# Order of TensorE's work in two attention layers, and at their ends

**Profile.** How to read it: one execution, slowest core, us unless ns; L and a number is a source line. 1 busy time by engine, 2 the same in 40 slices (tenths; PEclk the granted TensorE clock), 3 DMA queues, 4 the chain that set the end, 5 groups by cost and what they waited for, 6 DMA issues and landing times.

```text
span 2506.4 us, 71984 instructions
## 1 busy us (share of the span) xinstructions
PE 2446.5 (98%) x20544; PEld 2295.0 (92%) x20544; DVE 2291.1 (91%) x8795; ACT 1661.3 (66%) x5713; POOL 814.6 (33%) x1516
## 2 busy tenths in 40 slices
PE   8999999999999999999999999999999989999998
PEld 7888999989999999999999989989999979999998
DVE  6998888889998888999999899998989889999998
ACT  6888888884444444555555588877777775555555
POOL 1212112111111111334333345555555542333433
PEclk9999999999999999999999999999999999999999
DMA  6232333234323322543343432222322224334332
GB/s 146 69 84 67 81 84 79 70 77 115 71 61 73 72 66 61 145 101 99 92 103 99 104 104 64 63 63 65 76 70 63 63 63 97 97 91 105 100 90 81
DMA packets 636299, 211.72 MB, mean 84 GB/s; under 512 B 513008, under 2 KB 636144, under 8 KB 636144
## 3 DMA queue, kind: packets, MB, share of 16 engines
q1 hardware_dynamic: 636144, 210.19, 34.4%
HBM read 147.20 MB, written 62.91 MB: 84 GB/s over the span
## 4 chain that ended last, share of the span: by engine, by line
PE 86%; DVE 9%; issue 3%; ACT 1%; POOL 1%; DMA 0%; SPq 0%; DVEq 0%; POOLq 0%; ACTq 0%
PE bank L623 32%; PE bank L421 14%; PE bank L442 8%; PE bank L483 7%; PE bank L605 5%; PE bank L517 4%; PE bank L651 3%; PE bank L457 3%; PE bank L501 3%; PE bank L641 3%; PE bank L642 2%; DVE score L1054 2%; ACT prob L771 1%; PE bank L630 1%; PE bank L511 1%
## 5 line engine op out<-in xcount | busy, mean ns | idle before, releaser
L771 ACT ACTIVATE prob<-score,neg_max 128x128 f32<-128x128 f32 x1536 | 595.9, 393 | 120.2 <-DVE neg_max L1054 120.2
L623 PE MATMUL bank<-w_hi,xT_hi 128*128 128x384 f32 x1728 | 598.0, 346 | 0.0
L623 PE MATMUL bank<-w_hi,xT_lo 128*128 128x384 f32 x1728 | 581.6, 337 | 0.0
L623 PE MATMUL bank<-w_lo,xT_hi 128*128 128x384 f32 x1728 | 581.3, 336 | 0.0
L421 PE MATMUL bank<-xT_hi,w_hi 128*128 128x256 f32 x1152 | 336.8, 292 | 13.2 <-DVE w_lo L944 10.3
L623 PEld LDWEIGHTS bank<-w_lo,xT_hi 128*128 128x128 f32 x1728 | 325.2, 188 | 0.0
L623 PEld LDWEIGHTS bank<-w_hi,xT_hi 128*128 128x128 f32 x1728 | 324.8, 188 | 0.0
L421 PE MATMUL bank<-xT_lo,w_hi 128*128 128x256 f32 x1152 | 324.6, 282 | 0.0
L421 PE MATMUL bank<-xT_hi,w_lo 128*128 128x256 f32 x1152 | 324.6, 282 | 0.0
L623 PEld LDWEIGHTS bank<-w_hi,xT_lo 128*128 128x128 f32 x1728 | 324.3, 188 | 0.0
L771 ACT ACTIVATION_READ_ACCUMULATOR prob<-score,neg_max 128x1 f32 x1536 | 294.8, 192 | 0.0
(11 more groups left out here) (125 smaller groups left out, 6358.0 us busy)
## 6 DMA issues: line engine op xcount, KB each, us to landing
between<-y_out SPq DMA_DIRECT2D x256, 192.0 KB, 1.9
x_in<-between SPq DMA_DIRECT2D x512, 96.0 KB, 2.9
x_res<-between SPq DMA_DIRECT2D x96, 384.0 KB, 3.3
adj_in<-in_adj SPq DMA_DIRECT2D x160, 128.0 KB, 3.0
x_in<-in_x SPq DMA_DIRECT2D x128, 96.0 KB, 3.1
x_res<-in_x SPq DMA_DIRECT2D x32, 384.0 KB, 3.3
out_dram<-y_out SPq DMA_DIRECT2D x64, 192.0 KB, 1.9
w_raw<-in_L_gnn_Wk SPq DMA_DIRECT2D x2, 576.0 KB, 5.6
```

Source lines behind the costliest of these rows:

```text
L623: last = nc.tensor.matmul(dst, xT[a][:, c, g * N:(g + 1) * N], w[b][:, weight, c, :], start=x == 0, stop=x == len(steps) - 1)
L771: last = nc.scalar.activation(prob[g][:, r, m, :], score[g][:, r, m, :], ACT.Exp, bias=neg_max[g][:, hd:hd + 1], scale=-1.0, accum_out=p_s ...
```

**Timings so far.**

- time, median of three runs: 2512.29 us
- profiled execution: time, span: 2508.23 us, 2506.4 us
- granted TensorE clock over the span: 0.996
- PE busy: 2446.5 us (98%)
- DVE busy: 2291.1 us (91%)
- ACT busy: 1661.3 us (66%)
- POOL busy: 814.6 us (33%)
- chain that ended last: PE 86%, DVE 9%, issue 3%, ACT 1%, POOL 1%

**Task.**

```python
x = _layernorm(x + _L0_gnn_ref(x, adj, ...))       # masked attention: q,k,v = x@W+b; softmax(q k + beta*adj, masked) v
x = _layernorm(x + _L1_gnn_ref(x, adj, ...))       # two convolutions:
#   u = softmax(h h^T / sqrt(d)); delta = u * adj; attn = delta / (sum(delta) + 1e-10)
#   ctx = (attn*upper) @ (h Wl + bl) + diag(attn) * (h Ws + bs) + (attn*lower) @ (h Wr + br)
#   relu(layernorm(ctx) * g + beta)
x = _layernorm(x + _L2_gnn_ref(x, adj, adj, ...))  # attention, bias spatial + edge = 2*adj; out @ Wo.T + bo
x = _layernorm(x + _L3_gnn_ref(x, adj, ...))       # one convolution of the same form
```

**Modification.** Five edits. The nine matmuls of a Q or K block run as three high by high, three with the weight's low part, three with the rows' low part, instead of block by block. The first six of the Q products, which need only the rows' high part, are issued ahead in both attentions: in the first at the head of the step as before, now without the wait for the low part, in the second between the scores of the first graph and `mix_heads`. In the first attention ACT's split of a weight block goes from near the end of the step to its head, and DVE's share from the end of the step to before the reciprocals of the second graph. The row products of the first pair of a convolution that follows an attention are issued in the attention's last step, before the scores of the second graph. The low part of the very first rows is made by DVE instead of POOL.

```diff
-                    steps = [(a, b, c) for c in range(C) for a, b in (("hi", "hi"), ("hi", "lo"), ("lo", "hi"))]
+                    steps = [(a, b, c) for a, b in (("hi", "hi"), ("lo", "hi"), ("hi", "lo")) for c in range(C)]
                     for n, (a, b, c) in list(enumerate(steps))[part[0]:part[1]]:
-                        if first and (a, b) == ("hi", "hi"):
-                            await_weight(weight, c)
+                        if first and b == "hi":
+                            pe.wait_ge((w_hi_ready, w_lo_ready)[a == "lo"], blocks_before(ph["p"]) + C * weight + c + 1)
...
-                    ahead = opening and main and ph["masked"]
-                    whole, none, some = (0, 3 * C), (0, 0), 6
-                    if ahead:
+                    whole, none, some = (0, 3 * C), (0, 0), 2 * C
+
+                    def q_of_high():
                         pe.wait_ge(xT_hi_ready, i + 2 + P0)
-                        pe.wait_ge(xT_lo_ready, i + 2 + P0)
                         opening_qk(o, 0, q_in_psum, q_free, start, ((0, some), none, none))
-                    if main and ph["masked"]:
+
+                    if opening and main and ph["masked"]:
+                        q_of_high()
+                    if main:
                         if not is_first(i):
                             weigh_values(I - 1, R0 - 2, o, 1)
                         scores(I, s, 0, is_first(i))
...
+                    if opening and not (main and ph["masked"]):
+                        q_of_high()
+                    if main and not is_first(i):
+                        mix_heads(I - 1, 1)
+                    if opening:
+                        pe.wait_ge(xT_lo_ready, i + 2 + P0)
                         opening_qk(o, 0, q_in_psum, q_free, start, ((some, 3 * C), whole, whole))
...
+                    if is_last(i):
+                        pe.wait_ge(v_ready, 2 * PAIRS * (k + 1))
+                        for g in range(2):
+                            products_of_rows(PHASES[ph["p"] + 1], 0, g)
                     if main:
                         scores(I, s, 1)
...
                 def step(i, s):            # convolution
-                    products_of_rows(i, I, 0)
-                    products_of_rows(i, I, 1)
+                    if not (is_first(i) and before["kind"] == "attention"):
+                        products_of_rows(ph, i, 0)
+                        products_of_rows(ph, i, 1)
...
+                    if main and ph["masked"]:          # ACT, head of the step
+                        split_weights(p + 1, split_here(p + 1, i))
...
-                        split_weights(p + 1, split_here(p + 1, i))
+                        if not ph["masked"]:
+                            split_weights(p + 1, split_here(p + 1, i))
...
+                        prepare(p + 1, i)              # DVE, first attention
                         rcp_of_all(I, 1)
...
                         row_mean(ph, i, 0)
-                        prepare(p + 1, i)
...
             transpose_rows(PHASES[0], 0, 0)
+            rows_low(PHASES[0], 0, 0)                  # DVE
...
-            rows_low(PHASES[0], 0, 0)                  # POOL
```

More of the change, by code:

```diff
@@ L405, in _, with products_of_rows @@
         def _(pe):
+            def products_of_rows(ph, i, g):
+                n = 2 * (i + PAIRS * ph["k"]) + g
+                pe.wait_ge(rows_transposed, i + 1 + PAIRS * ph["p"])
+                hold(pe, dT_ready, n - 1)
+                for c in range(C):
+                    cols = hT[:, c, g * N:(g + 1) * N]
+                    last = nc.tensor.matmul(U_BANKS[g][:, 0:N], cols, cols, start=c == 0, stop=c == C - 1)
+                last.then_inc(u_in_psum, 1)
             def attention(ph):
@@ L597, in convolution @@
                 ring = {("left", 0): 0, ("right", 0): 1, ("self", 0): 2, ("left", 1): 3, ("right", 1): 0, ("self", 1): 1}
[L599 to L606, removed]
                 def project(i, I, s, g, first):
```

**Estimate beforehand.** PE, busy for 98% of the span, was taken to bound the kernel. Second attention 9, first attention 2.5 and phase ends 1 sum to 12.5 us: 2512.3 - 12.5 = 2500 us, range 2495 to 2508.

**Outcome.** Faster: a run takes 0.69% less time than it did.

| | before | after |
|---|---|---|
| time, median of six runs each | 2511.99 us | 2494.56 us |
| spread of the runs | 2506.79 to 2515.33 | 2492.82 to 2495.08 |
| profiled execution: time, span | 2508.23, 2506.4 us | 2494.68, 2492.9 us |

The ratio is 0.9931, with a 95% interval of 0.992 to 0.9941: 17.4 us faster, 15 to 20 us by the interval. The profiled execution of before was one of its faster ones, about 4 us under its median, so the two traces differ by only 13.5 us.

The account below looks back on a forecast made before the run.

Parts of the forecast that it names:

- PE bounds the kernel: Whole kernel: PE is busy for 98% of the span, so what counts is how much of its idle time is filled.
- The six Q products fill the wait for `attT_lo` in the second attention: Second attention, after each pair's scores: the moved products save the whole gap, 31 x 0.35 = 10.9 us; 9 us kept.
- hidden margins of the other engines: Second attention: DVE and ACT seem not to set the pace, but a margin below 0.35 us would not show; 9 us kept.
- Moving the weight blocks in the first attention: First attention: filling DVE's and ACT's idle moments with the blocks returns some 2 to 3 us, entered as 2.5 us.
- The dropped wait for the rows' low part returns nothing: First attention: dropping this wait saves nothing, as PE did not stand at it.
- the start stays: Start of the kernel: it hangs on a load and does not change.
- The early row products: Phase ends: about 1 us gained between attention and projections at one end, nearly nothing at the other, where DVE's normalisation follows.
- The rival: Second attention: scores, softmax and POOL's scaling loop turn 0.35 us into prob-transpose waits; about 2510 us; chance of within 0.2%: 0.16.

**Where the prediction was right, and which steps failed.**

The forecast was 2500 us, 12.5 us less than before; measured were 2494.56 us, 17.4 us less, just outside the range of 2495 to 2508 us. The direction and the main mechanism were right: most of the gain, 11 us when timed alone, is the filled wait for `attT_lo` in the second attention. What failed is the size of two terms of the sum. Of that wait's 10.9 us only 9 were counted, where 12.3 us were won in the trace, and the moved weight blocks were put at 2.5 us, where they returned 5.3 us. The steps one by one:

- **PE bounds the kernel, so filled idle time is what counts.** Right: PE busy 2446.5 us before and 2447.1 us after.
- **The six Q products fill the wait for `attT_lo` in the second attention; full size 31 x 0.35 = 10.9 us, of which 9 us was kept for hidden margins of the other engines.** This is the main cause of the result, and its size was put too low. With this part alone in the kernel before, the time fell by 11 us (2510.19 to 2498.8 us), and the wait, 10.5 us in the 31 steps, was gone; with this part alone taken out of the kernel after, the wait was back with 10.2 us. The 31 steps took 596.0 us instead of 608.4 us: 12.3 us, 0.40 us a step. Two errors: nothing was to be held back, for no other engine stood close behind; and the wait view shows less than the stop costs, because the matmuls before it have modelled ends that cover its first part (5.83 instead of 6.22 us between two sets of scores, where 0.32 us was shown as idle).
- **Moving the weight blocks in the first attention returns 2 to 3 us.** In proportion the term that was furthest off. With this part alone the time fell by 5.3 us (interval 2.8 to 7.8 us). The nine steps with blocks lost 4.2 us, some 0.4 us each, because ACT's block stood ahead of its copies of `prob` and `attT`. In five steps PE waited for the copy of `prob`, 1.5 us in the wait view, a row that the prediction did not use. In the other four, the short delay at `attT` uncovered PE's own issue work, 0.73 us instead of 0.29 us to the next matmul, which no wait row names as ACT's. The centring of the next phase's vectors, 2.7 us on DVE, had made PE wait 1.9 us in one more step; moved alone, it took that step from 18.60 to 17.08 us. The prediction took the 3.5 us of waits for DVE's scores to lie in the steps with blocks; more than half of it was this one step, and the 0.4 us in each of the nine lay elsewhere.
- **The dropped wait for the rows' low part returns nothing, and the start stays.** Wrong by some 0.9 us in the traces; no run isolates it. Before, PE stood idle for 0.99 us ahead of its first Q products of the second pair, until POOL had made `xT_lo` (an instruction of 1.82 us), and the first scores came at 25.14 us. After, these products follow the V products at once and the first scores come at 24.21 us. PE did stand at this wait, once, under the name "issue". The wait is gone in all three traces with this part of the change. The first scores came at 24.21 and 24.23 us in two of them, but at 25.90 us in the third, where the granted clock was at half for a part of the start; the five without it have 25.05 to 25.71 us.
- **The early row products are worth 1 us at the second end and nearly nothing at the first.** Not seen in the time: alone they gave a ratio of 1.0003 (0.9993 to 1.0012). At the second end the traces bear the 1 us out where the granted clock is the same: PE's wait of 1.0 us for the scores is gone, and the end took 26.73 us with the early products against 27.80 and 27.83 us without, all at a granted clock of 0.88. The 27.88 us of the kernel after against 27.83 us before compares a clock of 0.82 with one of 0.88; the kernel after without the early products also had 0.82, and took 28.54 us. What failed is the first end, put at nearly nothing: there the early products cost 0.9 to 1.8 us at the same clock. The next link is DVE's normalisation, as was said: the wait for `delta` grew from 0.39 to 1.85 us, by the 1.50 us that left. What was not foreseen is TensorE's clock. At these ends PE waits a lot and the granted clock falls from 2.4 to 1.2 GHz for a while. Before, that fell on work with waits around it; in the three traces with the early products it fell on twelve transposes that the end hangs on, which took 2.48 to 2.82 us instead of 1.53 us. That the products moved it there is likely and not shown, for with the centring alone moved the transposes took 2.41 us as well. "TensorE: Matmul & The Clock Gate" of the Trainium skill, in its part "The HAM clock gate", gives the array an idle state at 1.2 GHz and a busy one at 2.4 GHz, set by how busy it has been recently. The rows agree on the levels: windows inside such a stretch show a granted clock of 0.50, and outside it 1.00.
- **The rival, a loop of softmax and scaling close behind PE that turns the saved time into a wait of the transposes.** It had no part: in the second attention after, no wait of PE is longer than 0.8 us.

The parts timed alone add up to 11.0 + 5.3 - 0.8 = 15.5 us, with 0.9 us from the start 16.4 us, against 17.4 us measured; each part has an interval of some 2.5 to 4 us either way, so the sum closes within the noise. Had the prediction taken the whole gap (12.3 us), the whole effect of the blocks (5.3 us) and nothing for the ends, it would have said 2494.7 us.

What stays open: the three traces with the early products (the kernel after, the kernel with them alone, and the kernel after with the Q products put back behind `mix_heads`) have the half clock also at the start of the second attention, 870 us later, and none of the five without them has it. From the first transpose of `delta` to the second attention's first scores they took 866.36 to 867.79 us, the others 864.70 to 865.54 us. Why was not tried, and the timed medians do not show it beyond their intervals.

**What to carry to other kernels.**

Here a short wait of the bounding engine that returned in every step was worth its full length, and somewhat more than the wait view said; independent work of that engine that was ready earlier filled it without moving anything else. Measure such a gap from start to start against the gap-free case, not by the idle time in the brackets. Read every wait row of the bounding engine, the small ones too: the 1.5 us for ACT's copy of `prob` pointed at a loss that the moved blocks took away. A small job on a helper engine belongs where that engine waits anyway, not ahead of the copy that the bounding engine stands for. One step of the second attention takes 21.25 us among those of 19.17 us (21.23 us before). In its trace DVE does the same centring, 2.8 us, ahead of the second graph's scores, and ACT waits 2.9 us for them; no run moved it. Compare the ends of a phase only between traces with the same granted clock over them.

**What the runs showed of the hardware that was not expected.**

TensorE's own issue work cost nothing where its queue ran ahead of the array: with the weight blocks moved, the matmul behind the loop's branch came 0.25 to 0.33 us after the last transposes began. In the kernel before, those transposes came less than 0.1 us late at the end of the loop body, and the same matmul came 0.70 to 0.74 us after them.

The granted clock was at half not only where PE waited but also behind the waits, so that it met the work there: in the kernel after, 0.92 in the 21 us around the start of the second attention (1.00 before), 0.66 in 5 us of the first projections. Windows of the kernel after, then of the kernel before, for PE alone (us, busy and count, PEclk, DMA share, GB/s):

```profile
1425.00:1446.00 21.00, 17.99 (x160) 0.92 0.79 209
569.50:574.50 5.00, 4.76 (x19) 0.66 0.83 167
```

```profile
1425.00:1446.00 21.00, 18.23 (x163) 1.00 0.69 184
569.50:574.50 5.00, 4.61 (x28) 1.00 0.31 95
```

How long the clock stayed at half differed between traces with the same code at that place: over the second end it was 0.88 in the kernel before and 0.82 in the kernel before with the centring alone moved, and the end took 27.83 and 29.11 us. So a difference of 1 or 2 us at such a place cannot be read from one trace. The trace with the early products alone is 4.0 us longer than that of the kernel before (2510.4 against 2506.4 us), while the medians differ by 0.6 us, within the interval.
